# Second half of a feed-forward block on one Trainium2 core: block scales computed earlier, a rounding constant made on ScalarE, low halves made on TensorE

## The chip, the cores and the metric
The kernel runs on one core of one Trainium2 chip. The metric is the device time of one execution in microseconds. TensorE (PE in the views, its weight loads PEld), VectorE (DVE), ScalarE (ACT) and GpSimd (POOL) work side by side; SyncE (SP) issues transfers. They wait for each other by semaphores.

## The reference, cut to what matters
A decoder layer on 1024 tokens of 512 values: self-attention, a second attention, and a feed-forward block with quantised activations and weights. Only the last block is touched:

```python
def _fp8_block_qdq(v):                    # blocks of 16 columns
    s = max(max(abs(block)) / 448, 1e-8)
    return (block / s).astype(float8_e4m3fn).astype(float32) * s

def _quant_act(x2d, reorder_index, select_num):    # select_num = 128
    g = max(max(abs(x2d)) / (448 * 6), 1e-8)       # one value for all tokens
    xr = (x2d / g)[:, reorder_index]
    ...
    q1 = _fp8_block_qdq(outl)                      # the last 128 columns
    q2 = _fp8_block_qdq(outl - q1)
    ...
h = silu(gate) * up                                # 1024 x 1376
Am, gm = _quant_act(h, ri_mid, SELECT)
y = Am @ Wd.T * gm                                 # back to 1024 x 512
```

The global value `gm` of the hidden activations needs the whole of `h`, so the second half of the block (quantise `h`, multiply by `Wd`) starts only when the first half (gate, up, silu) is over for all tokens.

## The kernel before
The layer is a row of phases: self-attention, second attention, weight preparation, and last `feed_forward_phase`. All work in 8 tiles of 128 tokens (NT = 8).

**First half.** For each tile TensorE makes the gate and up products in four chunks of 344 columns (`gate_up`, L1967), three half-precision passes each, into two pairs of PSUM banks, GA and UA. ScalarE takes the tanh (L1769). VectorE forms the hidden value in float32 (`hidden`, L1851 and L1854) in the buffer H, which the trace calls p_gathered, and reduces the block maxima to `hmax` (`largest`, L1861). Between the chunks VectorE quantises the next tile's tokens: `token_ratios` and `token_rounding` (L1825 to L1833), then GpSimd (L1747 to L1749), then `token_products` (L1838 to L1842), after which TensorE transposes them (L1955) ahead of its last up chunk. This order is written out by hand, as a hardware loop of seven bodies and an eighth behind it. Each engine takes its own instructions strictly in order.

**Between the halves.** VectorE reduces all maxima to one per partition (L1887), GpSimd spreads the maximum over the partitions (L1753), and VectorE computes from it the floor and all block scales at once: scale, reciprocal and scale over gm, each 128x688 (L1803, L1804, L1895).

**Second half.** Per tile, in VectorE's order: `over_scale` of the next tile (divide by the scale in place, L1912; keep the exponent bits in `mm`, L1914), `x_add` for the tile two back (L1900), `h_lo` for the tile one back (L1907), then `quantise` (add and subtract a rounding constant, L1921 and L1922; scale into the single buffer `hq`, L1927; the last 128 columns a second time, L1928 to L1932). ScalarE turns the exponents into the rounding constant (`magnitude`, L1780) and copies the transposed `hq` to half precision as the high half of `hT` (L1758). `h_lo` is the rest, transposed value minus high half. TensorE transposes `hq` in 11 pieces (`transpose_hidden`, L1984, float32, into three banks TB) and then multiplies (`down_product`, L1994): 33 matmuls of 512 columns into the single bank YB, for each of 11 pieces high x high, high x low, low x high. It waits for all of `h_lo` before the first. SyncE stores a tile of the output as soon as `x_add` has added it.

`own.link` means that VectorE waits for its own instruction before it goes on, `own.mark` only counts it.

Of the kernel before, what the change touches and what calls it, by code (L numbers as in the profile page):

```python
# [1417 lines left out]
R4 = 1.5 * 2.0 ** 20  # L1418
EXPONENT = 0x7F800000
# [261 lines left out]
def feed_forward_phase(nc, X, XP, floor, A16, const, space, w16, wd16, out, sem):  # L1681
    with ExitStack() as stack:
# [3 lines left out]
        def ps(name, shape, dt=F32):  # L1686
# [26 lines left out]
        gm = sb("f_gm", [P, 3])  # L1713
        hs = sb("f_hs", [P, 3, NT, NBH])
        h_split = sb("f_h_split", [P, NT, SPLIT])
# [9 lines left out]
        YB = ps("f_YB", [P, DM])  # L1725
# [3 lines left out]
                 "ht_lo y_full y_read y_stored max_ready scales_ready e_ready m_ready mt_ready xq_rounded shift_ready pool_own").split()  # L1729
# [26 lines left out]
        def _(act):  # L1756
# [20 lines left out]
            def magnitude(t):  # L1777

                act.wait_ge(s["e_ready"], t + 1)
                nc.scalar.activation(mm[:, t % 2, :], mm[:, t % 2, :], ACT.Relu, scale=R4, bias=m_shift[:, :])\  # L1780
                    .then_inc(s["m_ready"], 1)
# [3 lines left out]
            for t in range(NT):  # L1785
                if t + 1 < NT:
                    magnitude(t + 1)
                for c in range(3):
# [3 lines left out]
                    ins.then_inc(s["ht_hi"], 1)  # L1792

        @block.vector
        def _(dve):
# [4 lines left out]
            dve.sem_inc(s["a_lo"], 1)  # L1800

# [44 lines left out]
            BODY = 4 + 1 + 1 + 9 + NC  # L1846
# [16 lines left out]

            def body(t, last):
# [13 lines left out]
                largest(t, 3)  # L1878
                assert last or own.n == BODY, (own.n, BODY)

# [5 lines left out]
            dve.wait_ge(s["max_ready"], 2 * NT)  # L1886
            nc.vector.tensor_reduce(h1[:, :], hmax[:, :, :], AX.XY, ALU.max).then_inc(s["hmax_ready"], 1)  # L1887
            own.link(nc.vector.tensor_copy(h_split[:, :, :], H[:, :, FF - SPLIT:]))
# [4 lines left out]
            own.link(nc.vector.tensor_scalar(gm[:, 2:3], gm[:, 0:1], 1 / WS, None, ALU.mult))  # L1893
            scales(hs[:, 0], hs[:, 1], hmax[:, :, :], hfloor[:, :])
            nc.vector.tensor_scalar(hs[:, 2], hs[:, 0], gm[:, 1:2], None, ALU.mult).then_inc(s["scales_ready"], 1)  # L1895
            dve.wait_ge(s["scales_ready"], 1)

            def x_add(t):
                dve.wait_ge(s["y_full"], t + 1)
                nc.vector.scalar_tensor_tensor(X[:, t, :], YB[:, :], gm[:, 2:3], X[:, t, :], ALU.mult, ALU.add)\  # L1900
                    .then_inc(s["y_read"], 1)

            def h_lo(t):
                for c in range(3):
                    dve.wait_ge(s["ht_hi"], t * 3 + c + 1)
                    for n, w, lo in transposed_parts(c):
                        ins = nc.vector.tensor_tensor(hT[0:n, 1, lo:lo + w, :], TB[c][0:n, lo - 4 * c:lo - 4 * c + w, :],  # L1907
                                                      hT[0:n, 0, lo:lo + w, :], ALU.subtract)
                    ins.then_inc(s["ht_lo"], 1)

            def over_scale(t):
                own.link(nc.vector.tensor_tensor(blocks(H[:, t, :]), blocks(H[:, t, :]), spread(hs[:, 1, t, :], P, NBH),  # L1912
                                                 ALU.mult))
                nc.vector.tensor_scalar(mm[:, t % 2, :].bitcast(I32), H[:, t, :].bitcast(I32), EXPONENT, None,  # L1914
                                        ALU.bitwise_and).then_inc(s["e_ready"], 1)

            def quantise(t):

                h, m = H[:, t, :], mm[:, t % 2, :]
# [3 lines left out]
                if t == NT - 1:  # L1923
                    h_lo(t - 1)
                if t >= 1:
                    dve.wait_ge(s["ht_full"], t * 3)
                own.mark(nc.vector.tensor_tensor(blocks(hq[:, :]), blocks(h), spread(hs[:, 2, t, :], P, NBH), ALU.mult))  # L1927
                own.link(nc.vector.tensor_tensor(blocks(res[:, :]), blocks(h[:, FF - SPLIT:]),  # L1928
                                                 spread(hs[:, 0, t, OH:], P, SPLIT // QB16), ALU.mult))
                own.link(nc.vector.tensor_tensor(res[:, :], h_split[:, t, :], res[:, :], ALU.subtract))  # L1930
# [156 lines left out]
```

## Time and profile before
| | us |
|---|---|
| median of 3 runs | 1647.64 |
| lowest and highest | 1638.83, 1648.28 |
| the profiled execution | 1641.43 |
| its span in the trace | 1639.6 |
| feed-forward, first half (1385.1 to 1510.1) | 125.0 |
| from there to the first scaled tile (1518.4) | 8.3 |
| second half to the last addition (1637.0) | 118.6 |

The mean granted TensorE clock of the profiled execution is 0.954 of full speed. In the views, times are microseconds from the start of the span, and unless marked otherwise a row of the timeline is start, duration, engine, line, operation, output and inputs, shapes, count. A row with a count above one merges instructions, and its duration runs from the first start to the last end. PEclk is the granted clock as a share of 2.4 GHz, so that 0.50 is 1.2 GHz.

### The profile page before, as it was taken

To read this page: it belongs to the slowest core of one execution; us is meant where nothing else is said; L and a number is where in the kernel's file an instruction comes from. 1 tells how busy PE (TensorE), PEld (TensorE's weight loads), DVE (VectorE), ACT (ScalarE), POOL (GpSimd) and SP (SyncE) were. 2 spreads that over 40 slices of the span, in tenths; PEclk is the share of its full clock that TensorE was granted. 3 is DMA by queue.
4 is the path that set the end of the run, shared out by engine and by line. 5 is a ranking of instruction groups with operands and counts; after the bars stand their busy time and mean duration, and the time that the engine had idled before them with its cause. 6 is when DMAs were issued, how large, how long until landed. Compare 5 with 4: busy or idle time off the path is not lost. (4 is left out here: it accounts for less than half of the span.)

```text
span 1639.6 us, 33282 instructions
## 1 busy us (share of the span) xinstructions
PE 1440.8 (88%) x13767; PEld 893.3 (54%) x13767; DVE 1329.6 (81%) x1900; ACT 808.2 (49%) x1315; POOL 307.0 (19%) x274
## 2 busy tenths in 40 slices
PE   4787999999999999999999997768988867997576
PEld 2556656656666666666566563334444426664233
DVE  5597987987987987987997885388998867776995
ACT  2555564564555555655655642167666726221221
POOL 2001210220220220220230221144434302121000
PEclk9999999999999999999999998979999979999698
DMA  5111311311211211220210200210111104000000
GB/s 167 43 43 41 107 38 32 107 40 39 99 48 37 93 56 28 90 66 16 93 56 16 78 23 18 64 29 23 48 43 38 29 20 153 0 0 0 7 20 26
DMA packets 82349, 80.95 MB, mean 49 GB/s; under 512 B 15728, under 2 KB 63600, under 8 KB 82224
## 3 DMA queue, kind: packets, MB, share of 16 engines
q1 hardware_dynamic: 72768, 54.29, 10.9%
q0 software_dynamic: 9312, 24.66, 4.8%
q8 instruction: 98, 1.61, 0.4%
q10 hardware_dynamic: 144, 0.16, 0.1%
q14 instruction: 27, 0.22, 0.0%
HBM read 66.45 MB, written 12.65 MB: 48 GB/s over the span
## 5 line engine op out<-in xcount | busy, mean ns | idle before, releaser
L724 PE MATMUL OB<-o,aT 128*128 128x512 f16 x1536 | 338.5, 381 | 12.6 <-DVE o L507 12.6
L724 PEld LDWEIGHTS OB<-o,aT 128*128 128x128 f16 x1536 | 149.9, 98 | 197.0 <-issue 11.1
L724 PE MATMUL PJ<-w,XT 128*128 128x128 f16 x3072 | 186.3, 222 | 6.2 <-ACT lk_swap L378 6.2
L724 PEld LDWEIGHTS PJ<-w,XT 128*128 128x128 f16 x3072 | 181.1, 99 | 15.6 <-ACT lk_swap L378 8.7
L724 PE MATMUL PJ<-XT,w 128*128 128x512 f16 x768 | 172.9, 382 | 1.3 <-ACT lv L378 0.7
L378 ACT ACTIVATE lv<-PJ 128x512 f16<-128x512 f32 x64 | 38.1, 596 | 199.7 <-PE PJ L724 199.7
L724 PEld LDWEIGHTS PJ<-XT,w 128*128 128x128 f16 x768 | 73.8, 98 | 86.8 <-issue 4.0
L367 POOL DMA_DIRECT2D scratch<-unit x22 | 12.7, 582 | 574.7 <-DVE unit L617 574.7
L1994 PE MATMUL f_YB<-wd_ffn,f_hT 128*128 128x512 f16 (+1 forms) x264 | 68.6, 426 | 22.4 <-DVE f_hT L1907 22.4
L1107 POOL TENSOR_TENSOR x_qs<-x_qs,x_qsum 128x1024 f32<-128x1024 f32 x32 | 60.9, 1902 | 140.2 <-DVE x_qsum L1180 140.2
L659 DVE TENSOR_REDUCE k_raw<-s_sb 128x16 f32<-128x1024 f32 x32 | 39.0, 1220 | 51.6 <-ACT s_sb L469 51.6
L378 ACT ACTIVATE q_swap<-PJ 64x512 f32<-64x512 f32 x128 | 75.7, 591 | 1.5
L378 ACT ACTIVATE lk_swap<-PJ 64x512 f32<-64x512 f32 x128 | 75.7, 591 | 1.5
L577 DVE SCALAR_TENSOR_TENSOR X<-OB,X 128x512 f32<-128x512 f32 x64 | 43.8, 684 | 36.7 <-PE OB L724 36.7
L378 ACT ACTIVATE q_raw<-PJ 128x512 f32<-128x512 f32 x64 | 38.4, 599 | 69.0 <-PE PJ L724 68.8
L650 DVE TENSOR_TENSOR s_sb<-S,const 128x512 f32<-128x512 f32 x64 | 41.2, 684 | 36.8 <-PE S L848 36.8
L1290 PE MATMUL x_KB<-x_CS,x_w 128*128 (+1 forms) x128 | 38.2, 415 | 33.4 <-ACT x_ek L1027 23.2
L848 PE MATMUL S<-keys,qT 128*64 128x128 f32 x1024 | 63.9, 278 | 3.4 <-DVE aT L507 3.4
L1967 PE MATMUL f_GA<-w_ffn,f_A 128*128 128x344 f16 x384 | 62.2, 313 | 4.9 <-DVEq L1800 2.5
L848 PEld LDWEIGHTS S<-keys,qT 128*64 128x64 f32 x1024 | 56.1, 138 | 16.7 <-issue 13.7
L1967 PE MATMUL f_UA<-w_ffn,f_A 128*128 128x344 f16 x384 | 62.0, 312 | 0.0
L1994 PEld LDWEIGHTS f_YB<-wd_ffn,f_hT 128*128 128x128 f16 (+1 forms) x264 | 27.7, 107 | 61.6 <-DVE f_hT L1907 24.5
(263 smaller groups left out, 3043.3 us busy)
## 6 DMA issues: line engine op xcount, KB each, us to landing
w_raw<-w_q SPq DMA_DIRECT2D x32, 256.0 KB, 2.7
w_raw<-w_lv SPq DMA_DIRECT2D x32, 256.0 KB, 3.7
o_raw<-w_o SPq DMA_DIRECT2D x8, 1024.0 KB, 5.8
o_raw<-w_lo SPq DMA_DIRECT2D x8, 1024.0 KB, 9.0
scratch<-unit POOLq DMA_DIRECT2D x20, 256.0 KB, 2.8
p_down<-scratch_d SPq DMA_DIRECT2D x4, 688.0 KB, 7.6
X<-x SPq DMA_DIRECT2D x8, 256.0 KB, 7.2
kv_raw<-w_k SPq DMA_DIRECT2D x8, 256.0 KB, 4.2
```

What stands on the lines that cost most here:

```text
L367: pool.dma_start(scratch[u][r, :], unit16[0:d.n, u].rearrange("p a k -> p (a k)")).then_inc(u_stored, 16)
L378: return nc.scalar.activation(dst, src, ACT.Copy, scale=scale)
L577: nc.vector.scalar_tensor_tensor(X[:, t, :], OB[tile % 2][:, :], 1 / WS, X[:, t, :], ALU.mult, ALU.add).then_inc(x_added, 1)
L650: own.mark(nc.vector.tensor_tensor(s_sb[:, NT * kind:NT * kind + NT, :], S[:, kind::2, :], mask[:, 0:NT, :], ALU.add))
L659: own.link(nc.vector.tensor_reduce(rsum[:, :], s_sb[:, :, :], AX.X, ALU.add))
L724: last = nc.tensor.matmul(out, lhs(a), rhs(b), start=(n == 0), stop=(n == 3 * len(pairs) - 1))
L848: ins = nc.tensor.matmul(S[64 * s:64 * s + 64, 2 * t:2 * t + 2, :], qT[:, par, c], both[:, :, c], start=True, stop=True)
L1107: nc.gpsimd.tensor_tensor(v3, v3, r3, ALU.mult).then_inc(s["q_normed"], 1)
L1290: ins = nc.tensor.matmul(KB[j % 2][:, :], w16[:, 1, a, j * P:(j + 1) * P], mov, start=(a == 0), stop=(a == 1))
L1967: ins = nc.tensor.matmul(bank[:, 0:CW], A16[:, a, k, bass.ts(t, P)], w16[:, m, b, k, c * CW:(c + 1) * CW], start=(k == 0 and q == 0), stop ...
L1994: ins = nc.tensor.matmul(YB[:, :], hT[0:n, a, i, :], wd16[0:n, b, i, :], start=(i == 0 and q == 0), stop=(i == FT - 1 and q == 2))
```

## The change
Four things move or change, all in `feed_forward_phase`. (1) `tile_scales`, new, runs on VectorE at the end of each tile of the first half, behind `largest`, and computes that tile's scales, reciprocals and maximum; the floor, which needs the global maximum, is applied later. The reciprocal is held at the reciprocal of the floor inside the multiplication of `over_scale`, and two small instructions per tile in `quantise` apply it to the scale. (2) `over_scale` no longer works in place but writes to `hy`, two tile buffers laid over A16, so the copy `h_split` goes. The exponent mask goes: ScalarE makes the rounding constant by an Abs with a factor and a Relu. (3) `h_lo` goes from VectorE. In `low_halves`, new, TensorE multiplies `hq` by the identity in float32 into banks LB (UA's two and a new one), subtracts the high half by a product with a negative identity, and ScalarE copies the result to the low half of `hT`. (4) The output has two banks (GA's), and `down_product` runs its 22 matmuls with the high half first; only the last 11 wait for the low half. The diff, with eight leading blanks taken off and context shortened:

```diff
@@ -1416,6 +1416,8 @@
 R4 = 1.5 * 2.0 ** 20
+STEP = 2.0 ** 20 - 2.0 ** 10
+LEAST = 1e-37
 EXPONENT = 0x7F800000
@@ -1710,9 +1712,12 @@
 hfloor = sb("f_hfloor", [P, 1])
-gm = sb("f_gm", [P, 3])
+gm = sb("f_gm", [P, 4])
 hs = sb("f_hs", [P, 3, NT, NBH])
-h_split = sb("f_h_split", [P, NT, SPLIT])
+hy = A16[:, :, :, :].rearrange("p a k n -> p (a k n)").bitcast(F32)[:, 0:2 * FF].rearrange("p (o n) -> p o n", o=2)
+hso = sb("f_hso", [P, 2, SPLIT // QB16])
+htop = sb("f_htop", [P, NT])
+minus = sb("f_minus", [P, P], F16)
 o_amax = sb("f_o_amax", [P, 3, SPLIT // QB16])
@@ -1722,11 +1727,12 @@
 UA = [ps(f"f_UA{i}", [P, DM]) for i in range(2)]
-YB = ps("f_YB", [P, DM])
+YB = GA
+LB = [UA[i][:, :].rearrange("p (i n) -> p i n", i=4) for i in range(2)] + [ps("f_LB", [P, 4, P])]
          "aq_ready at_full a_hi a_lo gu_full th_ready gu_free hmax_ready hall_ready hq_ready ht_full ht_hi "
-         "ht_lo y_full y_read y_stored max_ready scales_ready e_ready m_ready mt_ready xq_rounded shift_ready pool_own").split()
+         "ht_lo y_full y_read y_stored max_ready scales_ready e_ready m_ready mt_ready xq_rounded shift_ready pool_own abs_ready minus_ready lo_full").split()
 s = {n: sem("f_" + n) for n in names}
@@ -1777,7 +1783,9 @@
         act.wait_ge(s["e_ready"], t + 1)
-        nc.scalar.activation(mm[:, t % 2, :], mm[:, t % 2, :], ACT.Relu, scale=R4, bias=m_shift[:, :])\
+        nc.scalar.activation(mm[:, t % 2, :], hy[:, t % 2, :], ACT.Abs, scale=STEP).then_inc(s["abs_ready"], 1)
+        act.wait_ge(s["abs_ready"], t + 1)
+        nc.scalar.activation(mm[:, t % 2, :], mm[:, t % 2, :], ACT.Relu, bias=m_shift[:, :])\
             .then_inc(s["m_ready"], 1)
@@ -1790,6 +1798,11 @@
             ins.then_inc(s["ht_hi"], 1)
+        for c in range(3):
+            act.wait_ge(s["lo_full"], t * 3 + c + 1)
+            for n, w, lo in transposed_parts(c):
+                ins = copy(hT[0:n, 1, lo:lo + w, :], LB[c][0:n, lo - 4 * c:lo - 4 * c + w, :])
+            ins.then_inc(s["ht_lo"], 1)
@@ -1798,6 +1811,7 @@
     dve.sem_inc(s["a_lo"], 1)
+    nc.vector.tensor_scalar(minus[:, :], ident, -1.0, None, ALU.mult).then_inc(s["minus_ready"], 1)
@@ -1843,7 +1857,7 @@
     PRO = own.n
-    BODY = 4 + 1 + 1 + 9 + NC
+    BODY = 4 + 1 + 1 + 9 + NC + 3
@@ -1860,6 +1874,13 @@
                                 hb, AX.X, ALU.max, apply_absolute_value=True).then_inc(s["max_ready"], 1)
+
+    def tile_scales(t):
+        dve.wait_ge(s["max_ready"], 2 * t + 2)
+        own.mark(nc.vector.tensor_reduce(htop[:, bass.ds(t, 1)], row(hmax[:, bass.ds(t, 1), :]), AX.X, ALU.max))
+        own.link(nc.vector.tensor_scalar(row(hs[:, 0, bass.ds(t, 1), :]), row(hmax[:, bass.ds(t, 1), :]),
+                                         1 / FP8_MAX, LEAST, ALU.mult, ALU.max))
+        own.link(nc.vector.reciprocal(row(hs[:, 1, bass.ds(t, 1), :]), row(hs[:, 0, bass.ds(t, 1), :])))
@@ -1876,6 +1897,7 @@
         largest(t, 3)
+        tile_scales(t)
         assert last or own.n == BODY, (own.n, BODY)
@@ -1883,51 +1905,39 @@
     own.enter(PRO1, 0, 0)
-    dve.wait_ge(s["max_ready"], 2 * NT)
-    nc.vector.tensor_reduce(h1[:, :], hmax[:, :, :], AX.XY, ALU.max).then_inc(s["hmax_ready"], 1)
-    own.link(nc.vector.tensor_copy(h_split[:, :, :], H[:, :, FF - SPLIT:]))
+    own.wait()
+    nc.vector.tensor_reduce(h1[:, :], htop[:, :], AX.X, ALU.max).then_inc(s["hmax_ready"], 1)
     dve.wait_ge(s["hall_ready"], 1)
     own.link(nc.vector.reciprocal(gm[:, 1:2], gm[:, 0:1]))
-    own.link(nc.vector.tensor_scalar(gm[:, 2:3], gm[:, 0:1], 1 / WS, None, ALU.mult))
-    scales(hs[:, 0], hs[:, 1], hmax[:, :, :], hfloor[:, :])
-    nc.vector.tensor_scalar(hs[:, 2], hs[:, 0], gm[:, 1:2], None, ALU.mult).then_inc(s["scales_ready"], 1)
-    dve.wait_ge(s["scales_ready"], 1)
+    own.mark(nc.vector.tensor_scalar(gm[:, 2:3], gm[:, 0:1], 1 / WS, None, ALU.mult))
+    own.link(nc.vector.reciprocal(gm[:, 3:4], hfloor[:, :]))
         dve.wait_ge(s["y_full"], t + 1)
-        nc.vector.scalar_tensor_tensor(X[:, t, :], YB[:, :], gm[:, 2:3], X[:, t, :], ALU.mult, ALU.add)\
+        nc.vector.scalar_tensor_tensor(X[:, t, :], YB[t % 2][:, :], gm[:, 2:3], X[:, t, :], ALU.mult, ALU.add)\
             .then_inc(s["y_read"], 1)
-    def h_lo(t):
-        for c in range(3):
-            dve.wait_ge(s["ht_hi"], t * 3 + c + 1)
-            for n, w, lo in transposed_parts(c):
-                ins = nc.vector.tensor_tensor(hT[0:n, 1, lo:lo + w, :], TB[c][0:n, lo - 4 * c:lo - 4 * c + w, :],
-                                              hT[0:n, 0, lo:lo + w, :], ALU.subtract)
-            ins.then_inc(s["ht_lo"], 1)
-
     def over_scale(t):
-        own.link(nc.vector.tensor_tensor(blocks(H[:, t, :]), blocks(H[:, t, :]), spread(hs[:, 1, t, :], P, NBH),
-                                         ALU.mult))
-        nc.vector.tensor_scalar(mm[:, t % 2, :].bitcast(I32), H[:, t, :].bitcast(I32), EXPONENT, None,
-                                ALU.bitwise_and).then_inc(s["e_ready"], 1)
+        nc.vector.scalar_tensor_tensor(blocks(hy[:, t % 2, :]), spread(hs[:, 1, t, :], P, NBH), gm[:, 3:4],
+                                       blocks(H[:, t, :]), ALU.min, ALU.mult).then_inc(s["e_ready"], 1)
-        h, m = H[:, t, :], mm[:, t % 2, :]
+        h, m = hy[:, t % 2, :], mm[:, t % 2, :]
+        own.mark(nc.vector.tensor_scalar(hs[:, 2, t, :], hs[:, 0, t, :], hfloor[:, :], gm[:, 1:2],
+                                         ALU.max, ALU.mult))
+        own.mark(nc.vector.tensor_scalar(hso[:, t % 2, :], hs[:, 0, t, OH:], hfloor[:, :], None, ALU.max))
         dve.wait_ge(s["m_ready"], t + 1)
         own.link(nc.vector.scalar_tensor_tensor(h, h, M_FLOOR, m, ALU.subtract, ALU.subtract))
-        if t == NT - 1:
-            h_lo(t - 1)
         if t >= 1:
-            dve.wait_ge(s["ht_full"], t * 3)
+            dve.wait_ge(s["lo_full"], t * 3)
         own.mark(nc.vector.tensor_tensor(blocks(hq[:, :]), blocks(h), spread(hs[:, 2, t, :], P, NBH), ALU.mult))
         own.link(nc.vector.tensor_tensor(blocks(res[:, :]), blocks(h[:, FF - SPLIT:]),
-                                         spread(hs[:, 0, t, OH:], P, SPLIT // QB16), ALU.mult))
-        own.link(nc.vector.tensor_tensor(res[:, :], h_split[:, t, :], res[:, :], ALU.subtract))
+                                         spread(hso[:, t % 2, :], P, SPLIT // QB16), ALU.mult))
+        own.link(nc.vector.tensor_tensor(res[:, :], H[:, t, FF - SPLIT:], res[:, :], ALU.subtract))
         second(res[:, :], hfloor[:, :])
@@ -1938,11 +1948,8 @@
             x_add(t - 2)
-        if 1 <= t < NT - 1:
-            h_lo(t - 1)
         quantise(t)
     x_add(NT - 2)
-    h_lo(NT - 1)
     x_add(NT - 1)
@@ -1984,19 +1991,42 @@
+    def low_halves(t):
+        if t >= 1:
+            pe.wait_ge(s["ht_lo"], t * 3)
+        for c in range(3):
+            for i in range(4 * c, min(4 * c + 4, FT)):
+                n = rows_of(i)
+                nc.tensor.matmul(LB[c][0:n, i - 4 * c, :], hq[:, i * P:i * P + n], ident,
+                                 start=(i % 4 == 0), stop=False)
+        for c in range(3):
+            pe.wait_ge(s["ht_hi"], t * 3 + c + 1)
+            for i in reversed(range(4 * c, min(4 * c + 4, FT))):
+                n = rows_of(i)
+                ins = nc.tensor.matmul(LB[c][0:n, i - 4 * c, :], minus[0:n, 0:n], hT[0:n, 0, i, :],
+                                       start=False, stop=(i % 4 == 0))
+            ins.then_inc(s["lo_full"], 1)
+
     def down_product(t, first):
-        pe.wait_ge(s["ht_lo"], t * 3 + 3)
-        if not first:
-            pe.wait_ge(s["y_read"], t)
+        if t >= 2:
+            pe.wait_ge(s["y_read"], t - 1)
         for i in range(FT):
             n = rows_of(i)
-            for q, (a, b) in enumerate(PASSES):
-                ins = nc.tensor.matmul(YB[:, :], hT[0:n, a, i, :], wd16[0:n, b, i, :],
-                                       start=(i == 0 and q == 0), stop=(i == FT - 1 and q == 2))
+            for b in range(2):
+                nc.tensor.matmul(YB[t % 2][:, :], hT[0:n, 0, i, :], wd16[0:n, b, i, :],
+                                 start=(i == 0 and b == 0), stop=False)
+        for i in range(FT):
+            n = rows_of(i)
+            if i % 4 == 0:
+                pe.wait_ge(s["ht_lo"], t * 3 + i // 4 + 1)
+            ins = nc.tensor.matmul(YB[t % 2][:, :], hT[0:n, 1, i, :], wd16[0:n, 0, i, :],
+                                   start=False, stop=(i == FT - 1))
         ins.then_inc(s["y_full"], 1)
+    pe.wait_ge(s["minus_ready"], 1)
     for t in range(NT):
         transpose_hidden(t)
+        low_halves(t)
         down_product(t, t == 0)
```

## Rows read from the trace of the kernel before
**Rows 1.** The page: each engine's busy time and share of the span.
```profile
PE 1440.8 (88%) x13767; PEld 893.3 (54%) x13767; DVE 1329.6 (81%) x1900; ACT 808.2 (49%) x1315; POOL 307.0 (19%) x274
```

**Rows 2.** Windows by stretch: start:end, length, busy per engine, PEclk, DMA share, GB/s.
```profile
1449.90:1465.20 15.30, 14.81 (x102) 9.68 (x101) 11.90 (x29) 3.71 (x6) 3.59 (x3) 1.00 0.00 0
...
1571.00:1584.10 13.10, 9.73 (x38) 4.11 (x37) 12.62 (x23) 2.96 (x5) 0.00 (x0) 0.74 0.05 20
```

**Rows 3.** Timeline, first half, last loop tile: start, us, engine, line, operation [idle before].
```profile
1480.58 0.68 DVE L1825 TENSOR_REDUCE f_amax<-f_XP 128x32 f32 x1
1481.29 0.24 DVE L1803 TENSOR_SCALAR f_scale<-f_amax,f_floor 128x32 f32<-128x32 f32 x1
...
1487.53 0.29 DVE L1838 TENSOR_TENSOR f_res<-f_XP,f_xq 128x128 f32<-128x128 f32 x1 [0.35 <-POOL f_xq L1749]
...
1497.63 0.51 DVE L1851 SCALAR_TENSOR_TENSOR f_gate<-f_th,f_GA 128x344 f32<-128x344 f32 x1 [1.66 <-ACT f_th L1769]
```

**Rows 4.** VectorE's reciprocals by width: ns least/median/most, first and last start.
```profile
L1804 DVE RECIPROCAL f_rec<-f_scale x7: 352/353/353, 1386.1 to 1481.6; 128x32 f32<-128x32 f32 x7
L1804 DVE RECIPROCAL f_hs<-f_hs x1: 4455/4455/4455, 1513.3 to 1513.3; 128x688 f32<-128x688 f32 x1
```

**Rows 5.** Timeline between the two halves.
```profile
1510.12 0.87 DVE L1887 TENSOR_REDUCE f_h<-f_hmax 128x1 f32<-128x688 f32 x1
...
1511.94 0.15 DVE L1890 TENSOR_SCALAR f_gm<-f_hall 128x1 f32<-128x1 f32 x1 [0.35 <-POOL f_hall L1753]
...
1518.42 1.59 DVE L1912 TENSOR_TENSOR p_gathered<-p_gathered,f_hs 128x1376 f32<-128x1376 f32 x1
...
1521.02 1.44 ACT L1780 ACTIVATE f_mm<-f_mm,f_m_shift 128x1376 f32<-128x1376 f32 x1 [12.93 <-DVE f_mm L1914]
...
1523.25 1.58 DVE L1921 SCALAR_TENSOR_TENSOR p_gathered<-f_mm,p_gathered 128x1376 f32<-128x1376 f32 x1
...
1531.71 2.61 PE L1984 MATMUL f_TB<-const,f_hq 128*128 128x128 f32 x11 [24.11 <-DVE f_hq L1932]
```

**Rows 6.** Timeline of one tile of the second half.
```profile
1544.02 1.58 DVE L1912 TENSOR_TENSOR p_gathered<-p_gathered,f_hs 128x1376 f32<-128x1376 f32 x1
...
1545.42 1.52 ACT L1758 ACTIVATE f_hT<-f_TB 128x512 f16<-128x512 f32 x4 [9.20 <-PE f_TB L1984]
1545.64 0.88 DVE L1914 TENSOR_SCALAR f_mm<-p_gathered 128x1376 int32<-128x1376 int32 x1
1546.43 0.74 DVE L1900 SCALAR_TENSOR_TENSOR X<-f_YB,f_gm,X 128x512 f32<-128x512 f32 x1
...
1547.10 1.80 DVE L1907 TENSOR_TENSOR f_hT<-f_TB,f_hT 128x512 f16<-128x512 f32 x4
...
1548.95 8.98 PE L1994 MATMUL f_YB<-wd_ffn,f_hT 128*128 128x512 f16 x33 [2.80 <-DVE f_hT L1907]
...
1552.06 1.59 DVE L1927 TENSOR_TENSOR f_hq<-p_gathered,f_hs 128x1376 f32<-128x1376 f32 x1
...
1557.13 1.59 DVE L1912 TENSOR_TENSOR p_gathered<-p_gathered,f_hs 128x1376 f32<-128x1376 f32 x1
```

**Rows 7.** Timeline, TensorE and the last addition, at the end.
```profile
1628.93 7.30 PE L1994 MATMUL f_YB<-wd_ffn,f_hT 128*128 128x512 f16 x33 [1.77 <-DVE f_hT L1907]
1636.27 0.75 DVE L1900 SCALAR_TENSOR_TENSOR X<-f_YB,f_gm,X 128x512 f32<-128x512 f32 x1 [7.39 <-PE f_YB L1994]
```

**Rows 8.** Timeline, second attention: float32 products (L1395) and transposes (L1312).
```profile
1316.93 1.06 PE L1395 MATMUL x_GB<-x_U_sb,x_GT 128*128 128x128 f32 x8
1317.83 1.04 PE L1312 MATMUL x_TB<-const,x_qs 128*128 128x128 f32 x8
```

**Rows 9.** The page: narrow half-precision products, xcount | busy, mean ns | idle.
```profile
L724 PE MATMUL PJ<-w,XT 128*128 128x128 f16 x3072 | 186.3, 222 | 6.2 <-ACT lk_swap L378 6.2
```

**Rows 10.** Windows of 2 us, TensorE: length, busy (count), PEclk, DMA share, GB/s.
```profile
1538.00:1540.00 2.00, 2.00 (x7) 0.62 0.00 0
...
1550.00:1552.00 2.00, 2.00 (x6) 0.50 0.00 0
```

## The prediction
> **What bounds the kernel now.** I read the page first: TensorE is busy for 88% of the span, VectorE for 81% [rows 1]. An average over phases says nothing about the phase that is changed, so I cut the last 255 us into tiles. In the first half a tile takes 15.3 us and TensorE works for 14.8 of them at full clock; in the second half a tile takes 13.1 us, VectorE is busy for 12.6 and TensorE for 9.7, part of it at 1.2 GHz [rows 2]. The timeline says who sets each period.
>
> First half: `token_ratios` starts at 1480.58, runs through GpSimd, and VectorE resumes at 1487.53 after waiting only 0.35 us for it [rows 3]. From there `token_products`, the transposes, the last up chunk, the tanh, `hidden` and `largest` follow with no gap worth naming, and behind `largest` comes the next `token_ratios`. This ring crosses all engines and has no slack, though VectorE is idle elsewhere in the tile. TensorE, at 14.8 of 15.3, is only about 0.3 us behind it.
>
> Between the halves VectorE alone works, from 1510.12 to 1518.42, 8.30 us, of which one reciprocal takes 4.46 [rows 4, 5].
>
> Second half: VectorE's scale multiplications start at 1544.02 and 1557.13, a period of 13.11 us without gaps. TensorE starts its products 2.80 us after its transposes ended, because it waits for `h_lo` [rows 6].
>
> **The change part by part.** (a) *`tile_scales` in the first half.* It adds three VectorE instructions per tile, behind `largest` and ahead of `token_ratios`, in the ring itself. The reduction 86 to 1: about 0.24 (0.87 for 688 wide [rows 5] and near 0.2 of fixed cost). The scale, 86 wide: 0.24, as 32 wide [rows 3]. The reciprocal: 0.353 at 32 columns and 4.455 at 688 give 6.25 ns a column, so 0.69 at 86 [rows 4]. Three waits add about 0.1. Together 1.3 us, bounds 0.9 (the reciprocal as at 32) and 1.5. What else moves: the first two chunks' `hidden` start later, which holds up TensorE's third chunk by under 1 us; TensorE has 0.3 plus the new 1.3 us of room, so this stays hidden, and would show if the room were gone. Six tiles precede a `token_ratios`: +7.8. The seventh precedes the last body, where VectorE idles for 1.66 us [rows 3] and hides it. The eighth counts in (b). Making `minus` costs 0.2 once. Bounds for the half: 0 (if the ring had slack that I don't see) and +9.2.
>
> (b) *Between the halves.* Now: 8.30. After: `tile_scales` 1.3, a reduction of 8 values 0.2, GpSimd's answer 0.95 (1510.99 to 1511.94 [rows 5]), five one-column instructions at 0.15 to 0.2, 0.95. That is 3.4, so -4.9. The copy `h_split` lies beside GpSimd and brings nothing by going. Bounds -5.3 and -4.4.
>
> (c) *The head.* From the first scaling to the first transposes is 13.29 now (1518.42 to 1531.71). `quantise` then needs 8.46 from its first addition at 1523.25 [rows 5]. After: scaling 1.6, Abs and Relu 1.44 each as the Relu now takes [rows 5], waits 0.2, then 8.5: 13.2, so -0.1. In later tiles both lie under `quantise` of the tile before and cost nothing; if that cover went, 1.5 us.
>
> (d) *A tile of the second half, VectorE.* The mask goes (0.79 and a wait [rows 6]), `h_lo` goes (1.80, less the overlap with its neighbour, 1.72 [rows 6]), two small instructions come at 0.24: 13.11 - 0.83 - 1.72 + 0.48 = 11.0 us. `over_scale` as a two-operation instruction costs what L1921 costs, 1.58 against 1.59 [rows 5, 6].
>
> (e) *The same tile, TensorE.* Transposes 11 x 0.11 = 1.2 (8 in 1.04 with a tail [rows 8]). The float32 products with the identity are new: no row has them on `hq`, but L1395 has the same shape and type and issues two instructions for each; four products take 0.90 (1316.93 to 1317.83 [rows 8]), 0.225 each, 2.5 for 11. The nearest rows bound them: 1.2 if they ran like transposes, 4.7 at the lower clock. I take 2.5, the row of the same operation. The negative identity: 11 x 0.06 = 0.7, from 186.3 us busy for 3072 [rows 9]. The products: 33 in 7.30 with a tail, 7.1 [rows 7]. Sum 11.5 us. TensorE used to wait 4.2 us between transposes and products; now the identity products fill that time. So **the bound moves from VectorE (11.0) to TensorE (11.5)**, and the tile falls from 13.1 to 11.5 provided the clock stays up. ScalarE has 2.9 for the constant and 1.5 for each copy [rows 6], 6.0 of 11.5.
>
> Late next: `hq` is single, so VectorE may write it only after `low_halves` of the tile before, 4.5 us after TensorE begins a tile. VectorE gets there 0.2 + 0.66 + 0.48 + 3.15 = 4.5 us after, then needs 5.1 (1552.06 to 1557.13 [rows 6]). The next `hq` is ready at about 9.8 of 11.5: 1.7 us to spare.
>
> (f) *Whole second half from the first transposes.* Before: 1531.71 to 1637.02, 105.3 [rows 5, 7]. After: TensorE begins at 1.2 GHz, since it idled for 24 us; before, it reached full clock 8 us on, with a wait in between [rows 10]. I take 5 us (bounds 3 and 8, half of each in time). Transposes 2.35 (2.61 less the tail), six identity products at 0.43, five at 0.225, subtraction 0.7: 6.8. Products 7.1: 13.9. Seven tiles at 11.5: 80.5. Tail and last addition 0.9. Sum 95.3, so -10.0.
>
> **Sum:** +0.2 + 7.8 - 4.9 - 0.1 - 10.0 = **-7.0 us**. The profiled execution took 1641.43 (span 1639.6 and 1.8 around it), so 1634.4 against it. It lies 6.2 below the median of the three runs; these four times average 1644.0, two near 1640 and two near 1648. Less 7.0 gives **1637.0**, which I predict. The gain in the second half is mostly paid back in the first.
>
> **The rivals.** *1. The clock does not stay up (slower).* Place: TensorE in the second half. Now it falls after some of the gaps ahead of L1994: the 2 us from 1550 ran at 0.50 [rows 10], the 33 products took 8.98 there against 7.30 at the end [rows 6, 7], and one whole tile was granted 0.74, which is 6.8 us at 1.2 GHz, 3.4 lost [rows 2]. When VectorE was the bound this was covered; with TensorE the bound each such stretch adds 1.7 to 3.4 us a tile, 12 to 24 for seven. It decides from 1.0 us a tile, or 2.0 us at the low clock, where the 7.0 are gone. Time 1649 to 1661, middle 1653. Against it: the gaps that preceded the falls are gone, and the first half, busy for 14.8 of 15.3, held 1.00 [rows 2]. For it: a third of each tile becomes transposes and identity work. The Trainium skill (TensorE: Matmul & The Clock Gate, Part 4: PE-mode transpose) states that transposes don't count as busy for the clock gate and that the full clock does not engage for them; by it, extended to the identity products, this rival would be the likely one. The row at 1317.83 has transposes at 0.11 us each, twice as fast as those from 1531.71, so they do run at full clock; whether they hold it no row shows.
>
> *2. VectorE stays the bound.* If the float32 products cost like transposes, TensorE needs 10.2 and the tile takes VectorE's 11.0: 3.5 less, 1633.5. Against: L1395.
>
> *3. The ring has slack.* If `tile_scales` hid in VectorE's idle time, 7.8 would stay: 1629. Against: the timeline has no wait where it is put, and its engine runs in order.
>
> *4. It does not do what it says.* If Abs needed another function table than Relu and Copy, ScalarE would load twice a tile, under its 5.5 us of room; only the head would pay some 1.3: 1638.
>
> **How the numbers follow.** About 1% (16 us) is what a measurement of this kernel can tell from no change. Chances: forecast 0.62 (1637), rival 1 0.14 (1653), rival 2 0.10, rival 3 0.08, rival 4 0.02, anything else 0.04. All but rival 1's upper part and rival 3's lower lie within 1%: same 0.81, faster 0.11 (rival 3, or the forecast on the lower of the two levels), slower 0.08. The forecast's own range is 1629 to 1643, from the two levels and the bounds of the cold start; taking in rivals 2 and 3 below and most of rival 1 above gives 1627 to 1652.
>
> **What would show it.** In the first half: a tile of 16.6 us, the reciprocal of 86 columns at 0.69, TensorE with gaps of up to 1 us. Between the halves: 3.4 us. In the second: a tile of 11.5 us, no wait of TensorE between transposes and products, a waiting `x_add` on VectorE, PEclk 1.00 after the first 5 us, identity products at 0.225. Wrong would be: a first half of unchanged length, `hq` late (TensorE waiting for L1932), PEclk under 0.9 in later tiles, or the identity products far from 2.5 a tile.

## The result, and the profile after

The changed kernel takes **1636.76 us** (median of 14 runs, 1631.81 to 1642.71) against 1644.60 for the kernel before (14 runs, 1638.59 to 1648.28); the ratio is 0.9965, 95% interval 0.9949 to 0.998, so 0.35% or some 5.8 us faster. The profiled execution took 1636.09, its span 1634.3. The prediction was 1637.0, with 1627 to 1652 as its range.

The total agrees better than its parts do. I cut both traces at the same four points: first and last start of `largest`, first transposes of `hq`, end of the last `x_add`.

| us | before | predicted change | after | measured change |
|---|---|---|---|---|
| up to the first `largest` | 1399.1 | +0.2 | 1397.9 | -1.2 |
| first half, first to last `largest` | 110.1 | +7.8 | 122.4 | +12.3 |
| last `largest` to first transposes | 22.5 | -5.0 | 16.8 | -5.7 |
| transposes to last addition | 105.3 | -10.0 | 94.6 | -10.7 |
| profiled execution | 1641.43 | -7.0 | 1636.09 | -5.3 |

So the second half gained what was said, the first half lost over half as much again, and 1.2 us are a difference ahead of the changed code. The chain that ended last shows the second half's new owner. Columns: start, duration, engine and line; one tile and the start of the next, from that view of the changed kernel:

```profile
1552.30 1.79 PE f_UA L2000 x16
1555.37 4.75 PE f_GA L2016 x22
1560.12 2.38 PE f_GA L2022 x11
1562.50 1.20 PE f_TB L1991 x11
...
1628.53 2.39 PE f_GA L2022 x11
1630.95 0.75 DVE X L1919
```

It is TensorE without a break up to the last addition: transposes (L1991), identity products (L2000), subtraction (L2006, too short for this list), 22 and 11 products. A tile is 11.40 us, from 1552.14 to 1563.54 in the window below (start:end, length, busy time of PE, PEld, DVE, ACT, POOL, granted clock, DMA share, GB/s):

```profile
1552.14:1563.54 11.40, 11.40 (x80) 7.53 (x78) 10.55 (x20) 5.71 (x12) 0.00 (x0) 1.00 0.06 23
```

Against [rows 2], TensorE's busy time went from 9.73 of 13.1 to all of 11.4, the granted clock from 0.74 to 1.00, and VectorE's from 12.62 to 10.55. VectorE now waits, in `x_add`, as the timeline of one tile shows (the bracket is idle time and what ended it):

```profile
1560.56 1.65 DVE L1923 SCALAR_TENSOR_TENSOR f_A<-f_hs,f_gm,p_gathered 128x1376 f32<-128x1376 f32 x1
1562.54 0.75 DVE L1919 SCALAR_TENSOR_TENSOR X<-f_GA,f_gm,X 128x512 f32<-128x512 f32 x1 [0.34 <-PE f_GA L2022]
1563.20 0.32 DVE L1929 TENSOR_SCALAR f_hs<-f_hs,f_hfloor,f_gm 128x86 f32<-128x86 f32 x1
1563.44 0.23 DVE L1931 TENSOR_SCALAR f_hso<-f_hs,f_hfloor 128x8 f32<-128x8 f32 x1
```

The mask L1914 and `h_lo` L1907 of [rows 6] are gone, the two small instructions take their place. ScalarE runs Abs and Relu back to back with no table load between them:

```profile
1556.40 1.36 ACT L1786 ACTIVATE f_mm<-f_A 128x1376 f32<-128x1376 f32 x1
1557.79 1.44 ACT L1788 ACTIVATE f_mm<-f_mm,f_m_shift 128x1376 f32<-128x1376 f32 x1
```

**The first half is where the forecast was most off.** The end of its last loop tile in the changed kernel:

```profile
1488.91 0.87 DVE L1875 TENSOR_REDUCE f_hmax<-p_gathered  x1
...
1489.91 0.24 DVE L1880 TENSOR_REDUCE f_htop<-f_hmax  x1
1490.07 0.19 DVE L1881 TENSOR_SCALAR f_hs<-f_hmax  x1
1490.40 0.69 DVE L1883 RECIPROCAL f_hs<-f_hs  x1
...
1491.71 0.69 DVE L1839 TENSOR_REDUCE f_amax<-f_XP 128x32 f32 x1 [0.61 <-DVE f_hs L1883]
```

From the start of `largest` to the start of `token_ratios` there are 2.80 us; before it was 0.79, 1480.58 [rows 3] less the start of this row of the kernel before, and it began 0.08 before `largest` ended:

```profile
1479.79 0.87 DVE L1861 TENSOR_REDUCE f_hmax<-p_gathered  x1
```

The addition is 2.01 us, not 1.3, and the tile is 17.33 us (two successive starts of `largest`, 1471.58 and 1488.91). The three instructions cost what was worked out. What the sum lacked is 0.13 between the end of `largest` and the reduction, the lost overlap of 0.08, and above all 0.61 us in which VectorE does nothing after its reciprocal. The same reciprocal outside the loop, behind the eighth tile, is waited for too before the next instruction, and has no such gap:

```profile
1521.55 0.69 DVE L1883 RECIPROCAL f_hs<-f_hs 128x86 f32<-128x86 f32 x1
1522.35 0.16 DVE L1909 TENSOR_REDUCE f_h<-f_htop 128x1 f32<-128x8 f32 x1
```

That is 0.11 us. The theory from there: `own.link` behind the reciprocal makes VectorE's sequencer (the part that reads the program ahead of the engine) stand still until the engine is done, and only then does it turn the loop; before, it turned the loop while the 0.87 us of `largest` still ran. The rival: `token_ratios` waits for something of its own.

The sequencer's own instructions (DVEq) stand in the traces and show the order. Columns: line, operation, count, ns least/median/most, first and last start. First the changed kernel, window 1488 to 1493, then the kernel before, 1478 to 1482:

```profile
L1903 DVEq ALU_OP  x1: 40/40/40, 1491.1 to 1491.1; - x1
L1903 DVEq FUSED_REGOPS  x1: 51/51/51, 1491.5 to 1491.5; - x1
L1839 DVEq FUSED_REGOPS  x1: 57/57/57, 1491.6 to 1491.6; - x1
```
```profile
L1881 DVEq ALU_OP  x1: 40/40/40, 1479.8 to 1479.8; - x1
L1881 DVEq FUSED_REGOPS  x1: 51/51/51, 1480.2 to 1480.2; - x1
```

L1903 and L1881 are the loop statement. In the changed kernel its turn begins at 1491.1, when the reciprocal has ended (1490.40 and 0.69), and one register instruction for `token_ratios` itself follows at 1491.6, 0.1 us before it starts. In the kernel before the same turn began at 1479.8, with `largest` just started.

### The profile page after: what moved, and what is told of

Its sections match the earlier page's. It is cut to its first block and busy times, and to the rows that moved or that the text cites. A ratio compares the mean times of both kernels' runs of the same rounds, so it can differ in the third digit from the quotient of the medians.

```text
span 1634.3 us, 33884 instructions
## 1 busy us (share of the span) xinstructions
PE 1459.0 (89%) x14031; PEld 917.8 (56%) x14031; DVE 1313.5 (80%) x1898; ACT 831.4 (51%) x1355; POOL 307.9 (19%) x274
## 5 line engine op out<-in xcount | busy, mean ns | idle before, releaser
L724 PEld LDWEIGHTS OB<-o,aT 128*128 128x128 f16 x1536 | 150.2, 98 | 197.0 <-issue 11.4
L1974 PE MATMUL f_GA<-w_ffn,f_A 128*128 128x344 f16 x384 | 63.1, 315 | 12.3 <-DVE p_gathered L1868 8.2
L848 PEld LDWEIGHTS S<-keys,qT 128*64 128x64 f32 x1024 | 56.8, 139 | 16.7 <-issue 13.7
L1775 ACT ACTIVATE f_th<-f_GA 128x344 f32<-128x344 f32 x32 | 14.6, 458 | 90.1 <-PE f_UA L1974 90.1
L364 POOL DMA_DIRECT2D scratch_d<-unit x12 | 9.0, 808 | 255.0 <-DVE unit L617 255.0
```

Of the source, the lines that this page charges most:

```text
L724: last = nc.tensor.matmul(out, lhs(a), rhs(b), start=(n == 0), stop=(n == 3 * len(pairs) - 1))
L848: ins = nc.tensor.matmul(S[64 * s:64 * s + 64, 2 * t:2 * t + 2, :], qT[:, par, c], both[:, :, c], start=True, stop=True)
L1974: ins = nc.tensor.matmul(bank[:, 0:CW], A16[:, a, k, bass.ts(t, P)], w16[:, m, b, k, c * CW:(c + 1) * CW], start=(k == 0 and q == 0), stop ...
```

## The experiments

Stage times of all runs, from one profiled execution each, cut as above. "Start" is the first `largest`; it depends on phases that no kernel here changes.

| kernel | start | first half | to transposes | second half | us |
|---|---|---|---|---|---|
| before | 1399.1 | 110.1 | 22.5 | 105.3 | 1641.43 |
| changed | 1397.9 | 122.4 | 16.8 | 94.6 | 1636.09 |
| e1, last wait of `tile_scales` out | 1406.0 | 118.1 | 16.8 | 95.0 | 1640.33 |
| e9, VectorE's loop written out | 1398.0 | 115.9 | 16.8 | 94.5 | 1629.74 |
| e2, `tile_scales` moved | 1406.4 | 110.3 | 16.8 | 94.0 | 1631.88 |
| e3, scales in bulk | 1404.0 | 110.2 | 21.4 | 95.0 | 1635.20 |
| e4, without low products | 1406.7 | 122.3 | 16.8 | 86.6 | 1636.84 |
| e5, low halves in transpose mode | 1403.0 | 122.4 | 16.8 | 87.3 | 1633.96 |
| e6, TensorE kept busy | 1400.0 | 122.4 | 16.7 | 92.2 | 1635.75 |
| e8, e2 and e5 and e6 | 1406.3 | 110.3 | 16.7 | 86.1 | 1623.78 |
| e10, e8 with the loop written out | 1397.3 | 108.5 | 16.7 | 86.1 | 1613.03 |
| e11, before with the loop written out | 1404.8 | 108.4 | 22.5 | 104.4 | 1644.47 |

### What the 0.6 us behind the reciprocal are
**e1.**
```diff
-    own.link(nc.vector.reciprocal(row(hs[:, 1, bass.ds(t, 1), :]), ...))
+    own.mark(nc.vector.reciprocal(row(hs[:, 1, bass.ds(t, 1), :]), ...))
```


> The changed kernel with one word changed: tile_scales no longer waits for its reciprocal before the loop turns. In the changed kernel the step from the start of largest to the start of the next token_ratios is 2.80 us in the loop, 0.62 of it idle after the reciprocal, where the same wait outside the loop costs 0.11. Theory A (the wait forbids VectorE to run ahead over the end of the loop body while an instruction still runs, so the loop's turn becomes visible): the idle 0.6 goes, a first-half tile falls from 17.3 to about 16.7 us, the first half is 3.7 us shorter. Theory B (the idle comes from what token_ratios itself waits for): the tile stays at 17.3 us.

Measured: the idle time is gone, `token_ratios` starts 0.08 us before the reciprocal ends. From the timeline of this kernel:

```profile
1493.51 0.87 DVE L1875 TENSOR_REDUCE f_hmax<-p_gathered  x1
1494.50 0.24 DVE L1880 TENSOR_REDUCE f_htop<-f_hmax  x1
...
1495.00 0.69 DVE L1883 RECIPROCAL f_hs<-f_hs  x1
1495.61 0.67 DVE L1839 TENSOR_REDUCE f_amax<-f_XP 128x32 f32 x1
```

2.10 us from `largest` to `token_ratios`, 0.70 less, and the first half 4.3 shorter. What is left over the 0.79 of before is 1.31, the size that was predicted for the three instructions with their waits. Theory B falls. The wait is the cause, but whether it is the wait as such or the loop's turn behind it is not told apart yet.

**e9.**
```diff
-    with dve.Fori(0, NT - 1) as t:
+    for t in range(NT - 1):
         body(t, False)
```


> The changed kernel with VectorE's loop over the first seven tiles written out, every wait kept, the last one of tile_scales too. It separates the two causes left for the 0.62 us idle ahead of token_ratios. Theory A (the loop's turn): no turn is left, so the idle falls to what the same wait costs outside the loop, 0.11, and a first-half tile takes 16.8 us instead of 17.33; first half 3 us shorter than changed. Theory B (the wait itself costs 0.6 in front of token_ratios): the tile stays at 17.3.

Measured, from its timeline:

```profile
1482.44 0.51 DVE L1865 SCALAR_TENSOR_TENSOR f_gate<-f_th,f_GA 128x344 f32<-128x344 f32 x1 [0.64 <-ACT f_th L1775]
1482.98 0.51 DVE L1868 SCALAR_TENSOR_TENSOR p_gathered<-f_gate,f_UA 128x344 f32<-128x344 f32 x1
1483.53 0.87 DVE L1875 TENSOR_REDUCE f_hmax<-p_gathered 128x43 f32<-128x688 f32 x1
1484.44 0.24 DVE L1880 TENSOR_REDUCE f_htop<-f_hmax 128x1 f32<-128x86 f32 x1
...
1484.83 0.69 DVE L1883 RECIPROCAL f_hs<-f_hs 128x86 f32<-128x86 f32 x1
1485.55 0.69 DVE L1839 TENSOR_REDUCE f_amax<-f_XP 128x32 f32<-128x512 f32 x1
```

With the wait kept, the gap is 0.03 us. Theory A is shown: the wait costs next to nothing by itself, it exposes the turn of the loop, with the 0.1 us of register work behind it. The first half gained 6.5 us and not the 3 that I expected, because dependent steps within the body shrank as well: gate to product 0.54 in place of 0.65, `largest` to the reduction 0.91 in place of 1.00, reduction to reciprocal 0.39 in place of 0.49. In the loop the addresses of this tile come from a register, and the rows lose their shapes with it; written out they are constants. The sequencer's records fit: in the changed kernel a register instruction of 0.06 us stands ahead of the reciprocal in each of the seven turns of the loop (L1883, from the view of that line), and in e9 there is none. That it computes the address is a reading.

```profile
L1883 DVEq FUSED_REGOPS  x7: 57/57/57, 1403.6 to 1507.6; - x7
```

### Whether the place or the work costs the first half
**e2.** `tile_scales` of the tile before, in VectorE's idle time between the first two `hidden` (1.35 us in the kernel before). The first tile has none to compute, so its body is written out ahead of a loop of six; the last tile's `tile_scales` stands behind the eighth body.
```diff
     hidden(t, 0)
+    if not first:
+        tile_scales(t - 1)
     hidden(t, 1)
...
     largest(t, 3)
-    tile_scales(t)
```


> The changed kernel with tile_scales of tile t-1 placed between hidden(t, 0) and hidden(t, 1), where VectorE idles 1.35 us for the tanh, and not behind largest. Theory A (only its place in the ring costs the first half 12 us): a first-half tile is back at 15.3 us, the first half at about 125, the whole at about 1637 - 12 = 1625, ratio to the kernel before 0.988. Theory B (the extra VectorE work itself, or its semaphores, slows the half wherever it stands): a tile above 16.5 us, the whole near 1633.

Measured: 1622.71 us median, ratio 0.9869 (0.9838 to 0.990). The first half is 110.3, as before the change. Its timeline:

```profile
1487.38 0.87 DVE L1875 TENSOR_REDUCE f_hmax<-p_gathered  x1
1488.17 0.68 DVE L1839 TENSOR_REDUCE f_amax<-f_XP 128x32 f32 x1
...
1492.16 0.24 DVE L1880 TENSOR_REDUCE f_htop<-f_hmax  x1
1492.31 0.27 DVE L1881 TENSOR_SCALAR f_hs<-f_hmax  x1
1492.72 0.69 DVE L1883 RECIPROCAL f_hs<-f_hs  x1
1493.53 0.51 DVE L1865 SCALAR_TENSOR_TENSOR f_gate<-f_th,f_GA 128x344 f32<-128x344 f32 x1
...
1495.14 0.29 DVE L1852 TENSOR_TENSOR f_res<-f_XP,f_xq 128x128 f32<-128x128 f32 x1 [0.45 <-POOL f_xq L1755]
```

`largest` is followed by `token_ratios` at 0.79 us again, and 1.4 us of work sits where VectorE had been idle; it still waits 0.45 for GpSimd afterwards. The same instructions cost 12 us in one place and nothing in the other.

**e3.** No `tile_scales`; `h1` from all of `hmax`, and behind the global maximum, for all tiles at once:
```diff
+    own.link(nc.vector.tensor_scalar(hs[:, 0], hmax[:, :, :], 1 / FP8_MAX, LEAST, ALU.mult, ALU.max))
+    own.link(nc.vector.reciprocal(hs[:, 1], hs[:, 0]))
```


> The changed kernel without tile_scales: all block scales and reciprocals are computed at once between the halves, as in the kernel before, the second half as changed. It separates the two parts. If the parts simply add: first half back at 125 us (12.5 less than changed), between the halves 2.7 - 1.2 + 0.6 + 4.5 + 0.7 = 7.4 us (4.6 more), second half unchanged with 11.4 us a tile; the whole about 8 less than changed, 1629, ratio 0.990. If the second half's gain hung on what tile_scales leaves behind, its tile would not be 11.4.

Measured: 1630.54 us median, ratio 0.9928 (0.9904 to 0.9951); first half 110.2, between the halves 4.6 more than in the changed kernel, a tile 11.40. The parts add. Doing the scales early as the change does it cost 12.2 to save 4.6, so the net gain of the change comes from its other parts.

This run also shows a term that the forecast put at nothing. Its reduction is the one of the kernel before, 688 wide, but the copy `h_split` does not follow it. GpSimd's instruction takes 0.38 us, beside the copy it takes 0.70, here from the timelines of the kernel before and of e3:

```profile
1510.91 0.68 DVE L1888 COPY f_h_split<-p_gathered 128x1024 f32<-128x1024 f32 x1
1511.13 0.70 POOL L1753 PARTITION_ALL_REDUCE f_hall<-f_h  x1 [23.70 <-DVE f_h L1887]
```
```profile
1516.15 0.38 POOL L1759 PARTITION_ALL_REDUCE f_hall<-f_h  x1 [23.59 <-DVE f_h L1908]
```

From the end of the reduction to VectorE's next step it is 0.95 us in the two kernels with the copy (before, e11) and 0.55 in the ten without. So the copy was not free beside GpSimd, it held the answer up by 0.4 us; by what, no run here shows.

### What bounds the second half
**e4.**
```diff
-    for i in range(FT):
-        ...
-        ins = nc.tensor.matmul(YB[t % 2][:, :], hT[0:n, 1, i, :], wd16[0:n, 0, i, :], ...)
```


> The changed kernel without the 11 products of the low half in down_product (the output lacks the low x high product). It takes 2.4 us a tile off TensorE, 11.4 to 9.0. Theory A (VectorE is right behind with its own 11.0 us of instructions): the tile falls to 11.0 us only, second half 3 us shorter, and TensorE waits 2 us a tile for L1942's hq. Theory B (VectorE would follow TensorE further down): the tile falls to 9 us, 16 us in all. The gap also shows whether TensorE's clock falls again at about 2 us of idle a tile, as it did before with 2.8 us ahead of L1994 and 1.2 behind it: I expect 1.00 in most tiles.

Measured: a tile takes 10.91 us, TensorE waits 1.66 for `hq` in each:

```profile
1579.88 1.42 PE L1991 MATMUL f_TB<-const,f_hq 128*128 128x128 f32 x11 [1.66 <-DVE f_hq L1942]
...
1590.78 1.42 PE L1991 MATMUL f_TB<-const,f_hq 128*128 128x128 f32 x11 [1.66 <-DVE f_hq L1942]
```

So VectorE's own tile is 10.91, half a microsecond behind TensorE's 11.40: theory A. The second half fell by 8.0 and not by 3 us: five tiles gave up 0.5 us each, but the first and the seventh 1.6 and the last 2.3, which I had left out. The granted clock stayed at 1.00 through gaps of 1.66 us.

**e5.**
```diff
-    nc.tensor.matmul(LB[c][0:n, i - 4 * c, :], hq[...], ident, start=(i % 4 == 0), stop=False)
+    nc.tensor.matmul(LB[c][0:n, i - 4 * c, :], hq[...], ident, start=(i % 4 == 0), stop=False, is_transpose=True)
```


> The changed kernel with the identity products of low_halves issued in transpose mode, as the first 11 transposes are, still accumulating the subtraction on top. In the changed kernel they take 2.45 us a tile as float32 products, the first transposes 1.2. It is rival 2 made real: TensorE needs 10.2 us a tile. Expected: the tile falls from 11.4 to VectorE's 10.96, as when the low products were left out, TensorE waits 0.7 us a tile for hq; first tile 1.2 to 2.4 shorter, last 1.2, six or seven times 0.44 between: second half 5 to 6 us shorter. If the subtraction does not accumulate onto a transposed value the output would be off. The clock could fall with two rounds of transposes in a row: then a tile of 12 us or more and PEclk under 0.9.

Measured: eight of these pieces start to end in 1.04 us where 16 records of eight products took 1.95, and the tile goes down to VectorE's 10.91:

```profile
1576.75 1.04 PE L2000 MATMUL f_UA<-const,f_hq 128*128 128x128 f32 x8
```

The second half fell by 7.3, somewhat more than expected. The first and the last tile gave 1.2 us each, as they should; but the second, third and seventh also gave 1.25, 0.95 and 1.2 where 0.44 had been put. The second took 10.15 us, TensorE's own time: VectorE had got ahead during the slow first tile and had `hq` ready (1553.2) 1.7 us before TensorE took it (1554.89). A float32 product with the identity costs twice a transpose here, and the subtraction accumulates onto a transposed value. The clock rose and then held 1.00 in every later tile. What TensorE did before it rose, from the timeline and from windows (length, busy, clock, DMA share, GB/s):

```profile
1542.21 2.58 PE L1991 MATMUL f_TB<-const,f_hq 128*128 128x128 f32 x11 [18.42 <-DVE f_hq L1942]
1544.59 1.92 PE L2000 MATMUL f_UA<-const,f_hq 128*128 128x128 f32 x8
```
```profile
1542.21:1546.93 4.72, 4.72 (x22) 0.50 0.00 0
1547.00:1548.00 1.00, 1.00 (x14) 0.82 0.00 0
```

After 18.4 us of idling it did 22 transposes and nothing else for 4.72 us, then 0.44 us of subtraction, and the clock rose at about 1547.4 (0.82 over the microsecond from 1547 is 0.36 us at half clock and the rest at full).

**e6.**
```diff
+    for j in range(78):
+        nc.tensor.matmul(LB[2][:, :, :], w16[:, 0, 0, 0, 0:P], w16[:, 0, 0, j % KT, 0:DM], start=True, stop=True)
     for t in range(NT):
         transpose_hidden(t)
```


> The changed kernel with 78 matmuls of 512 columns on weights, their result unused, on TensorE behind gate_up, in the 18.4 us in which it idles ahead of the first transposes; nothing else waits for them. It isolates the cold start, term (f). In the changed kernel the first tile runs at 1.2 GHz for 4.9 us and takes 13.9 us, not 11.4. Theory A (the low clock is all of that difference): 78 x 0.216 = 16.8 us, clock at 1.00 when hq is ready, first tile 11.4, VectorE's wait of 2.1 us for low_halves gone, whole 2.4 us shorter. Theory B (the first tile is long for other reasons, as VectorE waits): nothing gained.

Measured: the second half is 2.4 us shorter and the first tile 11.46 in place of 13.87, the later ones 11.40 as before. Theory A: the low clock was all of it.

### A faster version
**e8** puts e2, e5 and e6 together.

> All three together on the changed kernel: tile_scales between hidden(t, 0) and hidden(t, 1), the 78 idle-time matmuls, and the low halves in transpose mode. If the gains add: first half 110.3 us from first to last largest (12.1 less than changed), second half 7 less; by the spans of like runs about 1637 - 12 - 7 = 1618, ratio to the kernel before 0.984. If the clock falls because transposes stand where products stood, the second half gives part of it back: 1622.

Measured: 1618.66 us median, ratio 0.9848 (0.9799 to 0.9897). First half 110.3, 12.1 less than changed; second half 86.1, 8.5 less, where e5 and e6 alone gave 7.3 and 2.4. They don't add in full, but not in the first tile: that is 10.25 in place of 13.87, the 1.2 and the 2.4 of e5 and e6 together. What is missing is in the second and third, 10.91 here, VectorE's own tile, where e5 had 10.15 and 10.45 behind its slow first tile.

**e10** is e8 with VectorE's loop written out.

> The version with tile_scales between hidden(t, 0) and hidden(t, 1), the 78 idle-time matmuls and the low halves in transpose mode, and besides VectorE's first-half loop written out. Writing it out took 6.5 us off the changed kernel's first half, 3.6 of it idle time behind tile_scales that this version doesn't have. The rest, 0.5 us a tile, came from closer steps between dependent instructions. If that holds here too, the ring goes from 15.3 to 14.8 us, against TensorE's own 14.7, first half 3 us shorter than 110.3, the whole at 1616, ratio 0.982. If TensorE is already the bound, under 1 us is gained.

Measured: **1612.03 us** median (1610.29 to 1619.87), ratio 0.9823 (0.9794 to 0.9852). It beats both kernels: 1.8% under the one before, where the change itself gave 0.35%. The first half gained 1.8 us, less than the 3 expected, with a tile of 15.0 us: TensorE's own work is 14.7.

**e11** is the kernel before with that loop written out.

> The kernel before with VectorE's first-half loop written out and nothing else. It says how much of the ring of the kernel before is the loop's own cost. If the steps between dependent instructions shrink as they did in the changed kernel (0.65 to 0.54 from gate to product), the ring goes from 15.3 to TensorE's bound of about 14.8, first to last largest from 110.1 to about 107. If not, it stays at 110.

Measured: 108.4 in the first half, 1.7 less, the same as in e10; again between my two expectations. With one execution each, the totals of e1, e4, e5, e6, e9 and e11 say little; the verdicts above go by their stages.

## Why the prediction was right in total and wrong in two of its terms

(a) `tile_scales`. The place in the ring, the missing slack and the durations (0.24, 0.20 and 0.69 against 0.24, 0.24, 0.69) were right, and so was it that the seventh is hidden: VectorE still waits 0.23 us before L1865 there. The failed step is "Three waits add about 0.1. Together 1.3 us, bounds 0.9 and 1.5": it is 2.01, outside the bounds, and the half 12.3 where +7.8 stood with +9.2 as the upper end. e1 and e9 show why: 0.6 us is the turn of VectorE's loop, which the last wait uncovered. The row that could have told me is in [rows 3]: `token_ratios` at 1480.58 begins before `largest`, started at 1479.79 and 0.87 long, is over. Something ran ahead there, and three waits were added behind it without pricing what they stop. TensorE's third chunk was held up by 1.36 us and not "under 1"; in that ring it stayed hidden.

(b) Between the halves 3.4 was predicted, 2.8 came, so -5.5, just outside the bounds of -5.3 and -4.4. The failed step is "The copy `h_split` lies beside GpSimd and brings nothing by going": with the copy gone the answer takes 0.55 and not 0.95 (e3). The rest is small: `tile_scales` 1.2 for 1.3, and 0.84 for 0.95 from the answer to the scaling, as the last two one-column instructions overlap.

(c) The head: 13.2 predicted, 13.16 measured (1523.90 to 1537.06); VectorE waits 1.02 us for the Relu.

(d) VectorE 11.0 predicted, 10.91 shown by e4. (e) TensorE 11.5 predicted, 11.40 measured: transposes 1.20, identity products 2.46, subtraction 0.6, products 7.13. The bound moved as forecast, and by the margin forecast. One reading there was wrong without touching the sum: TensorE waited 2.80 us between transposes and products, as the first part of the prediction says, and not 4.2, which takes in the transposes themselves. In the late check of `hq`, 4.5 and 5.1 make 9.6, not 9.8.

(f) 95.3 predicted, 94.6 measured; first tile 13.87 against 13.9. The 2-us windows of the changed kernel (length, busy, clock) show the cold start, put at 5 us:

```profile
1539.00:1541.00 2.00, 2.00 (x11) 0.50 0.00 0
1541.00:1543.00 2.00, 2.00 (x15) 0.71 0.00 0
1543.00:1545.00 2.00, 2.00 (x21) 1.00 0.01 4
```

With 0.71 over the middle window, 1.16 of its 2 us ran at half clock, so the rise lies at about 1542.2, 5.1 us after 1537.06.

So of the predicted -7.0, (a) was 4.5 too small a loss, and (b) and (f) together returned 1.4. On profiled executions -5.3 came out, of which 1.2 belongs to the phases ahead; the three stages alone make -4.1. By medians it is -7.8, by the ratio -5.8. That the predicted time came within 0.3 us of the median is luck: two errors of opposite sign, 4.5 and 1.4, and a base of 1644.0 averaged from four times, beside the 1644.6 of 14 runs.

The rivals. *1, the clock:* did not happen, PEclk is 1.00 in every tile after the start. The Trainium skill (TensorE: Matmul & The Clock Gate, Part 4: PE-mode transpose) says that the full clock does not engage for transposes, which don't count as busy. Here 3.7 us of each tile are transposes and identity products, the 11 transposes took 1.20 us at a granted clock of 1.00, and the clock held; in e8 two rounds of transposes follow each other directly, and it held as well. In e5 it even rose after 4.72 us of transposes alone and 0.44 us of subtraction. The rule and these measurements differ, and the measurements decide: the rule lends this rival no support here. *2, VectorE as the bound:* not in the changed kernel, but e5 made its condition true and the 10.9 us tile came. *3, slack in the ring:* no, the half grew by 12.3, and e2 shows where the slack is. *4, a table load:* none in the second half.

## What to carry to other kernels

Work that fits in an engine's idle time still costs its full length if it stands in the ring that sets the period: look for the idle gap in the timeline and put it there. A wait at the end of a loop body stops the engine's sequencer from turning the loop while its last instruction runs; count without waiting, or move the wait. An engine's instruction can also slow its neighbour's: here a copy beside GpSimd's reduction was worth 0.4 us by going. When work is taken off the bounding engine, add up the next one in full and at its full clock before the gain is named: here the two engines were 0.5 us apart, and transposing in place of a float32 identity product was worth that half.

## What the runs showed of the hardware that I had not expected

The turn of VectorE's loop leaves it idle for 0.6 us when nothing covers it, some 0.1 of it register work for the next instruction, and dependent steps in the loop are about 0.1 us longer than with constant addresses (e9). GpSimd's reduction over the partitions takes 0.70 us beside VectorE's copy and 0.38 without it (e3). TensorE's clock rose at the end of 5.16 us of which 4.72 were transposes (e5).

The two levels of the total that the prediction noted, near 1640 and near 1648, come from the second attention, which nothing here changed. The same 170 us of the changed kernel and of e2, length, busy times, granted clock:

```profile
1130.00:1300.00 170.00, 146.77 (x824) 77.98 (x824) 155.62 (x299) 115.97 (x229) 65.16 (x45) 0.96 0.16 42
```
```profile
1130.00:1300.00 170.00, 149.33 (x783) 76.66 (x782) 148.80 (x286) 110.95 (x219) 63.31 (x44) 0.88 0.16 42
```

Over all runs, with 0.94 to 0.96 in that window the first `largest` of the feed-forward starts at 1397 to 1400, with 0.88 or 0.89 at 1403 to 1407. The instructions are the same; why an execution takes the one or the other stays open. For a change of a few microseconds the stages say more than the totals.

It bears on the gain too. Of the 14 times before, 6 lie under 1641 us and average 1639.2, and 8 over 1643 average 1646.5; of those after, 10 lie under 1640 and average 1635.6, and 4 over 1641 average 1641.8. Compared level with level, the change is worth about 3.6 to 4.7 us, an estimate from these times that fits the -4.1 of the three stages. The rest of the 5.8 comes from more executions of the changed kernel falling on the lower level.
